# Gates of the first batch read into all partitions from DRAM, and the values' bias added to the turned outputs, in a fused attention and expert layer

### What is the reference?

```python
x = x + attention(layernorm(x))       # 16 heads of 64; q, k, v and output have biases
x = x + experts(layernorm(x))

# attention
v = (jnp.einsum('bnd,ed->bne', y, Wv) + bv).reshape(b_s, n, H, D_V).transpose(0, 2, 1, 3)
...
out = jnp.einsum('bhqk,bhkd->bhqd', softmax(q k^T * scale), v)
out = jnp.einsum('bne,de->bnd', out, Wo) + bo

# experts: 2 shared and 16 routed, of 64 hidden values; 4 of the 16 have a gate other than 0
up_s = jnp.einsum('th,seh->tse', xt, shared_up)
shared = jnp.einsum('tse,she->th', gelu(up_s), shared_down)
probs = softmax(xt @ router_w.T)
topk_p, topk_i = jax.lax.top_k(probs, TOP_K)
gate = zeros_like(probs).at[arange[:, None], topk_i].add(topk_p)
up_r = jnp.einsum('th,reh->tre', xt, routed_up)
act = gelu(up_r) * gate[:, :, None]
routed = jnp.einsum('tre,rhe->th', act, routed_down)
```

### Which lines change?

Batch 0's turned gates (16 rows of 512, float32) are copied to SBUF by ScalarE, written to a DRAM tensor, and read back by 16 DMAs, each of which repeats one row over 64 partitions. `activate` reads batch 0's gates from there, and batch 0's eight spreading products go. Batch 1's stay. The low part of batch 0's gates goes. The values' bias is added by `o_hi` and `o_lo`; `weigh_bias`, the parts of the bias and `output_bias` go.

```diff
+            sp.wait_ge(S["row_ok"], 1)
+            sp.dma_start(gate_rows, gate_row[:, :]).then_inc(S["row_out"], 16)
+            sp.wait_ge(S["row_out"], 16)
+            for c in range(RC):
+                for h in range(2):
+                    sp.dma_start(gate_all[h * DH:(h + 1) * DH, c, :],
+                                 gate_rows[2 * c + h:2 * c + h + 1, :].broadcast_to([DH, N])).then_inc(gate_in[c], 16)
...
-                act.activation(oT_hi[:, x % 2, :], ps_m[:, 0, :], ACT.Copy).then_inc(S["oTh_ok"], 1)
+                act.activation(oT_hi[:, x % 2, :], ps_m[:, 0, :], ACT.Identity, bias=v_bias(x)).then_inc(S["oTh_ok"], 1)
...
+            def gate_rows_out():
+                act.wait_ge(S["gT"], 1)
+                act.activation(gate_row[:, :], ps_m[0:NE, 1, :], ACT.Copy).then_inc(S["row_ok"], 1)
...
                     if x == PAIRS + 7 and at == place["gate_row"]:
-                        gate_hi(0)
+                        gate_rows_out()
...
             def o_lo(x):
                 dve.wait_ge(S["oTh_ok"], x + 1)
-                nc.vector.tensor_tensor(oT_lo[:, x % 2, :], ps_m[:, 0, :], oT_hi[:, x % 2, :], ALU.subtract).then_inc(S["oTl_ok"], 1)
-
-
-            def output_bias():
-                dve.wait_ge(S["b_turned"], 1)
-                nc.vector.tensor_tensor(b_out[:, :], ps_m[:, 1, 0:1], b_col[:, 3 * PAIRS:3 * PAIRS + 1], ALU.add).then_inc(S["b_out_ok"], 1)
+                nc.vector.scalar_tensor_tensor(out=oT_lo[:, x % 2, :], in0=ps_m[:, 0, :], scalar=v_bias(x), in1=oT_hi[:, x % 2, :],
+                                               op0=ALU.add, op1=ALU.subtract).then_inc(S["oTl_ok"], 1)
...
-                    if x == PAIRS + 7 and at == place["gate_lo"]:
-                        gate_lo(0)
...
                 dve.wait_ge(S["gelu"], k + 1)
-                dve.wait_ge(S["gbc"], i + 1)
+                dve.wait_ge(*((gate_in[c - 1], 32) if b == 0 else (S["gbc"], c)))
                 if k >= 3:
                     dve.wait_ge(S["down"], k - 2)
-                nc.vector.tensor_tensor(a32[:, k % 3, :], gl[:, k % RING, :], ps_o[:, i % 2, :], ALU.mult).then_inc(S["act_ok"], 1)
+                nc.vector.tensor_tensor(a32[:, k % 3, :], gl[:, k % RING, :], gate_all[:, c - 1, :] if b == 0 else ps_o[:, i % 2, :], ALU.mult).then_inc(S["act_ok"], 1)
...
-            def weigh_bias():
-                pe.wait_ge(S["bv_ok"], 2)
-                for j in range(PAIRS):
-                    c, d = AT[("o", j)], ps_m[:, 1, 0:1]
-                    wait_weights(c)
-                    ins = three(d, w_hi[:, c, :], w_lo[:, c, :], bv_hi[:, j:j + 1], bv_lo[:, j:j + 1],
-                                start=j == 0, stop=j == PAIRS - 1)
-                ins.then_inc(S["b_turned"], 1)
...
-                if c > 0:
-                    if i >= 2:
+                if b > 0 and c > 0:
+                    if c >= 3:
                         pe.wait_ge(S["act_ok"], i - 1)
-                    mm(ps_o[:, i % 2, :], sel[:, c - 1, :], gateT[:, b, :], start=True, stop=True).then_inc(S["gbc"], 1)
+                    mm(ps_o[:, i % 2, :], sel[:, c - 1, :], gateT[:, :], start=True, stop=True).then_inc(S["gbc"], 1)
...
             turn_o()
-            pe.wait_ge(S["gTl_ok"], 1)
-            spread_gates(1)
-            spread_gates(2)
             up(4)
             out_proj(LAST)
             down(0)
             up(5)
-            spread_gates(3)
             turn_x1(1)
             down(1)
             up(6)
-            spread_gates(4)
             down(2)
             up(7)
-            spread_gates(5)
             down(3)
-            spread_gates(6)
             turn_ln(3)
             up(8)
             down(4)
-            spread_gates(7)
             route(1)
             down(5)
             up(9)
-            spread_gates(8)
             down(6)
             up(10)
             turn_gates(1)
```

More of the change, by code:

```diff
@@ L32 @@
               gates1=3, gates2=4, gates3=10, gates4=11, x1=0, stats0=1, stats1=2, stats2=6, ln=0,
-              ln_lo=0, diff=0, bias=0, small=10, gate_lo=2)
+              ln_lo=0, diff=0, small=10)
 PE_FIRST = dict(proj_k=14, proj_q=15, proj_v=None)
@@ L63, in weight_chunks, with preln_layer @@
     return order
-def preln_layer(nc, y, yT, w, b_cols, rwT, out):
+def preln_layer(nc, y, yT, w, b_cols, rwT, gate_rows, out):
     B, N, D = y.shape
@@ L84, in preln_layer @@
     POOL_GROUPS = tuple(range(2, len(groups)))
-    BIAS_PAIR = 4
     BIAS_WITH = 5
@@ L109, in preln_layer @@
         b_col = sb("b_col", [P, 3 * PAIRS + 1], F32)
-        bv_hi = sb("bv_hi", [P, PAIRS], BF16)
-        bv_lo = sb("bv_lo", [P, PAIRS], BF16)
-        b_out = sb("b_out", [P, 1], F32)
         y_tok = sb("y_tok", [P, B, NB, D], F32)
@@ L135, in preln_layer @@
         gates = sb("gates", [P, B, NB, NE], F32)
-        gateT = sb("gateT", [P, B, N], BF16)
+        gateT = sb("gateT", [P, N], BF16)
         vt = sb("vt", [P, 2, NB, H // 2, 2 * DH + 1], BF16)
@@ L145, in preln_layer @@
         oT_lo = sb("oT_lo", [P, 2, N], BF16)
+        gate_row = sb("gate_row", [NE, N], F32)
+        gate_all = sb("gate_all", [P, RC, N], F32)
         sel = sb("sel", [P, RC, P], BF16)
@@ L156, in preln_layer @@
         ps_m = pb("ps_m", [P, 2, N])
-        names = """ident selz gate_zero w_hi_ok w_lo_ok w_lo_pool warm_ok b_in rw_in rw_ok bv_ok b_turned b_out_ok
+        names = """ident selz gate_zero w_hi_ok w_lo_ok w_lo_pool warm_ok b_in rw_in rw_ok
             pinit var_ok ln_chain rstd_ok shift_ok xn_first xn_dve xn_ok xT xT_hi_ok xT_lo_ok x1T_in
@@ L162, in preln_layer @@
             x1_turned x1_ok logits diff_ok rexp_ok gate_chain gates_ok
-            gT gTh_ok gTl_ok up gelu gbc act_ok al_ok al_dve down out_ok stored""".split()
+            gT row_ok row_out gTh_ok gTl_ok up gelu gbc act_ok al_ok al_dve down out_ok stored""".split()
         S = {n: sem(n) for n in names}
         y_in = [sem(f"y_in{b}") for b in range(B)]
+        gate_in = [sem(f"gate_in{c}") for c in range(RC)]
         w_in = [sem(f"w_in{k}") for k in range(len(groups))]
@@ L175, in tokens, with v_bias @@
             return NB - 1 - kc
+        def v_bias(x):
+            col = 2 * PAIRS + x % PAIRS
+            return b_col[:, col:col + 1]
         def high(t):
@@ L304, in make_selection @@
                                             pattern=[[-2, RC], [-1, 2], [0, DH]], channel_multiplier=1).then_inc(S["selz"], 1)
-                nc.gpsimd.memset(gateT[:, :, :], 0.0).then_inc(S["gate_zero"], 1)
+                nc.gpsimd.memset(gateT[:, :], 0.0).then_inc(S["gate_zero"], 1)
             for x in range(X):
@@ L375, in route_exp, with gate_hi @@
                 act.activation(rx[:, :, 0:NE], rt[:, 0, :, :], ACT.Exp).then_inc(S["rexp_ok"], 1)
-            def gate_hi(b):
+            def gate_rows_out():
+                act.wait_ge(S["gT"], 1)
+                act.activation(gate_row[:, :], ps_m[0:NE, 1, :], ACT.Copy).then_inc(S["row_ok"], 1)
+            def gate_hi():
                 act.wait_ge(S["gate_zero"], 1)
-                act.wait_ge(S["gT"], b + 1)
-                act.activation(gateT[0:NE, b, :], ps_m[0:NE, 1 - b, :], ACT.Copy).then_inc(S["gTh_ok"], 1)
+                act.wait_ge(S["gT"], 2)
+                act.activation(gateT[0:NE, :], ps_m[0:NE, 0, :], ACT.Copy).then_inc(S["gTh_ok"], 1)
             def ln_norm(n, src):
@@ L410, in _ @@
             weights_hi(3)
-            act.activation(bv_hi[:, :], b_col[:, 2 * PAIRS:3 * PAIRS], ACT.Copy).then_inc(S["bv_ok"], 1)
             act.wait_ge(S["rw_in"], 16)
@@ L473, in _ @@
             gelu(10)
-            gate_hi(1)
+            gate_hi()
             for k in range(11, K_ALL):
@@ L589, in normalise, with gate_lo @@
                                             rden[:, :, :].unsqueeze(3).broadcast_to([P, 2, NB, DH]), ALU.mult).then_inc(S["o_ok"], 1)
[L591 to L594, removed]
+            def gate_lo():
+                dve.wait_ge(S["gTh_ok"], 1)
+                nc.vector.tensor_tensor(gateT[32:32 + NE, :], ps_m[0:NE, 0, :], gateT[0:NE, :], ALU.subtract).then_inc(S["gTl_ok"], 1)
             def o_lo(x):
                 dve.wait_ge(S["oTh_ok"], x + 1)
-                nc.vector.tensor_tensor(oT_lo[:, x % 2, :], ps_m[:, 0, :], oT_hi[:, x % 2, :], ALU.subtract).then_inc(S["oTl_ok"], 1)
-            def output_bias():
-                dve.wait_ge(S["b_turned"], 1)
-                nc.vector.tensor_tensor(b_out[:, :], ps_m[:, 1, 0:1], b_col[:, 3 * PAIRS:3 * PAIRS + 1], ALU.add).then_inc(S["b_out_ok"], 1)
+                nc.vector.scalar_tensor_tensor(out=oT_lo[:, x % 2, :], in0=ps_m[:, 0, :], scalar=v_bias(x), in1=oT_hi[:, x % 2, :],
+                                               op0=ALU.add, op1=ALU.subtract).then_inc(S["oTl_ok"], 1)
             def add_wo(x):
@@ L611, in add_wo @@
                 if x % PAIRS == BIAS_WITH:
-                    dve.wait_ge(S["b_out_ok"], 1)
```

(20 more changed lines are left out.)

### What did one profiled run look like?

How to read it: one execution, slowest core, us unless ns; L and a number is a source line. 1 busy time by engine, 2 the same in 40 slices (tenths; PEclk the granted TensorE clock), 3 DMA queues, 4 the chain that set the end, 5 groups by cost and what they waited for, 6 DMA issues and landing times.

```text
span 230.4 us, 6426 instructions; the slowest of 8 cores (228.3 to 230.5 us)
## 1 busy us (share of the span) xinstructions
PE 217.7 (94%) x2656; PEld 121.5 (53%) x2656; DVE 182.7 (79%) x301; ACT 136.9 (59%) x247; POOL 176.0 (76%) x176
## 2 busy tenths in 40 slices
PE   7888999999999999999999989999998999999993
PEld 2322466555656566566555555556555557444430
DVE  3496799997999797978979998888898736587464
ACT  2665866758775677576646564956464457538430
POOL 1399889897979798889899987877778964375551
PEclk9997999999999999999999999999999999999999
DMA  6891000000000000000000000000000000000011
GB/s 133 254 305 63 3 3 1 6 0 3 3 0 3 3 3 0 3 1 3 3 0 3 3 1 3 0 3 3 1 3 3 0 3 3 0 0 4 1 46 46
DMA packets 4109, 5.28 MB, mean 23 GB/s; under 512 B 624, under 2 KB 2288, under 8 KB 4080
## 3 DMA queue, kind: packets, MB, share of 16 engines
q1 hardware_dynamic: 3520, 4.72, 7.0%
q10 hardware_dynamic: 560, 0.15, 0.3%
HBM read 4.35 MB, written 0.52 MB: 21 GB/s over the span
## 4 chain that ended last, share of the span: by engine, by line
PE 63%; DVE 23%; issue 6%; ACT 5%; POOL 1%; POOLq 0%; DVEq 0%; ACTq 0%
PE ps_s L861 14%; DVE mx L577 8%; PE ps_o L853 5%; PE ps_o L854 5%; PE ps_o L855 5%; PE ps_z L826 4%; PE ps_m L786 4%; PE ps_m L790 3%; PE ps_m L787 3%; PE ps_s L869 3%; DVE o_sb L588 3%; PE ps_o L939 3%; PE ps_m L891 3%; ACT p L429 3%; DVE q_lo L565 2%
## 5 line engine op out<-in xcount | busy, mean ns | idle before, releaser
L313 POOL TENSOR_TENSOR p_lo<-p 128x512 bf16<-128x512 f32 x126 | 133.3, 1081 | 26.7 <-ACT p L429 26.7
L429 ACT ACTIVATE p<-ps_s 128x512 f32<-128x512 f32 x128 | 69.7, 594 | 57.6 <-PE ps_s L861 30.4
L577 DVE TENSOR_REDUCE mx<-ps_z 128x2 bf16<-128x1024 f32 x61 | 74.5, 1221 | 8.3 <-PE ps_z L826 8.1
L853 PE MATMUL ps_o<-vt,p 128*128 128x65 bf16 x512 | 56.2, 193 | 0.6 <-DVE o_sb L588 0.4
L853 PEld LDWEIGHTS ps_o<-vt,p 128*128 128x128 bf16 x512 | 47.6, 97 | 16.3 <-issue 5.2
L854 PE MATMUL ps_o<-vt,p 128*128 128x64 bf16 x512 | 56.2, 195 | 0.0
L855 PE MATMUL ps_o<-vt,p_lo 128*128 128x65 bf16 x512 | 55.8, 192 | 0.0
L854 PEld LDWEIGHTS ps_o<-vt,p 128*128 128x128 bf16 x512 | 47.7, 97 | 5.6
L855 PEld LDWEIGHTS ps_o<-vt,p_lo 128*128 128x128 bf16 x512 | 47.8, 99 | 0.0
L861 PE MATMUL ps_s<-q_hi,kt 64*128 64x512 bf16 x128 | 25.2, 391 | 2.5 <-ACT p L429 1.7
L861 PE MATMUL ps_s<-q_lo,kt 64*128 64x512 bf16 x128 | 24.6, 380 | 0.0
(11 more groups left out here) (158 smaller groups left out, 374.5 us busy)
## 6 DMA issues: line engine op xcount, KB each, us to landing
w<-w SPq DMA_DIRECT2D x12, 256.0 KB, 8.5
x1T<-yT SPq DMA_DIRECT2D x1, 512.0 KB, 9.8
outT<-o_st SPq DMA_DIRECT2D x4, 128.0 KB, 1.9
y_tok<-y SPq DMA_DIRECT2D x1, 256.0 KB, 10.0
y_tok<-y SPq DMA_DIRECT2D x1, 128.0 KB, 2.7
y_tok<-y ACTq DMA_DIRECT2D x1, 128.0 KB, 3.3
w<-w SPq DMA_DIRECT2D x1, 128.0 KB, 8.3
b_col<-b_cols ACTq DMA_DIRECT2D x1, 12.5 KB, 4.5
```

The source lines that it names most:

```text
L313: nc.gpsimd.tensor_tensor(p_lo[:, h, kc, :], p32[:, h, kc, :], p_hi(h, kc), ALU.subtract).then_inc(S["plo_ok"], 1)
L429: act.activation(p32[:, h, kc, :], ps_s[:, s % 2, :], ACT.Exp, scale=SCALE).then_inc(S["exp_ok"], 1)
L577: nc.vector.tensor_reduce(mx[:, x % 2, :, t], max_banks(x, t)[:, :, :], AX.X, ALU.max).then_inc(S["max_ok"], 1)
L853: mm(d, ph, vh, start=(kc == 0 and t == 0), stop=False, skip_group_check=True)
```

### How long did it take before?

| | |
|---|---|
| time, median of 3 runs | 232.39 us (231.91 to 232.68) |
| profiled execution: its time / span of its slowest core | 232.27 us / 230.5 us |
| granted TensorE clock of the 8 cores | 0.993 to 1.000 |
| TensorE busy | 217.7 us (94%) |
| VectorE busy | 182.7 us (79%) |
| ScalarE busy | 136.9 us (59%) |
| GpSimd busy | 176.0 us (76%) |
| chain that ended last: TensorE, VectorE, ScalarE | 63%, 23%, 5% |
| highest DMA rate in a fortieth of the span | 305 GB/s |
| `spread_gates` (L1063), 16 products of 512 columns | 379 ns each, 198.1 to 224.7 us |
| `weigh_bias`, 24 products of 1 column (L786, L787, L790) | 163 to 166 ns each, starts 73.5 to 74.1 us |
| multiply by gates (L721), 16, one operand in PSUM | 682 ns each |
| turned outputs, high part (L371, Copy) / keys with bias (L355, Identity) | 597 ns / 690 ns |
| turned outputs, low part (L598) / queries with bias, low part (L565) | 681 ns / 741 ns |
| batch 0's gate rows, high part (L380) | 184.71 us, 0.59 us long |

### What did the forecast say?

TensorE works nearly without a gap, but VectorE's stretch was taken to set the end; the terms -0.5 -0.4 +1.2 +0.3 summed to +0.6 us, giving 233.0 us, range 231.5 to 234.5 us.

### Faster or slower?

The edit hardly moved the run time (-0.38%).

The changed kernel takes 231.41 us (median of 9 runs, 230.62 to 231.77), the kernel before 232.16 us in the same comparison (9 runs): ratio 0.9962, 95% interval 0.9948 to 0.9976. It is faster by 0.6 to 1.2 us; the forecast was 233.0 us, 0.6 us slower.

The account below looks back on a forecast made before the run.

Parts of the forecast that it names:

- Bias products gone: Pair loop: the 24 one-column products of the bias leave TensorE, worth up to 0.65 us, counted as -0.5 us.
- Eight spreading products gone: Before the second batch's gates: TensorE is spared 1.7 us, but VectorE hardly rests there, so -0.4 us.
- Two operands in SBUF: First batch's multiplies, 202 to 211 us: reading both operands from SBUF makes VectorE wait for GpSimd, +1.2 us.
- The bound of 0.37 us a multiply: Five multiplies between 202 and 211 us: each at most 0.37 us longer, at most 1.9 us together, 1.2 us taken.
- Longer high and low parts of the turned outputs: ScalarE's copy 0.09 us and VectorE's subtraction 0.06 us longer: 0.15 us in the last pair, some 0.15 in the loop.
- Gates' rows there in time: Round trip through DRAM from 185.3 us: rows there near 197 us, ahead of the first multiply at 199.5 us.
- the change takes three things away: Opening of the count of savings, which priced the bias products at -0.5 us and the eight spreading products at -0.4 us.

### Why was the prediction wrong?

The main cause of the gain is two side effects that the change has on places outside its subject, in the attention's loop, and both are shorter collisions of VectorE with GpSimd, worth 0.42 us each. A 16-column subtraction of VectorE, the low part of the router's weights, no longer waits out an operation of GpSimd. And GpSimd clears half as much ahead of its low parts of the probabilities, and with these low parts a subtraction of VectorE beside them, the low part of the keys, ends sooner. With both put back and all else of the change kept, the kernel took 232.46 us, ratio to before 0.9999 (0.9982 to 1.0017), against 231.41 us and 0.9962 of the changed kernel. What the change does openly nearly cancels.

In what follows the loop is cut where VectorE first touches a pair's finished output; the experts' stretch is the one from the statistics of the turned sum to the second batch's gates.

The steps one by one, each with the term that was forecast:

- Bias products gone, -0.5 us. Right: the stretch that held them, in which TensorE waits for nothing, became 0.57 us shorter (12.01 to 11.44 us).
- Eight spreading products gone, -0.4 us and not their full 1.7 us, since VectorE has the stretch. Right in kind and a little small: with the multiplies reading PSUM and the products gone, the experts' stretch took 9.12 us against 9.48 us before (-0.36), and with only the gates' way changed and the bias products kept, the stretch in front of it took 5.24 us against 5.45 (-0.21): 0.57 us.
- Two operands in SBUF, +1.2 us. Right in kind, a little large: the experts' stretch took 10.08 us with both operands in SBUF, 9.12 us with one in PSUM, so 0.96 us. The bound of 0.37 us a multiply was too small, as one took 1.23 us instead of 0.68, but not all five met GpSimd; together they took 0.81 us more, and VectorE waited 0.30 us for a 4-column operation of GpSimd that was held in turn.
- Longer high and low parts of the turned outputs, +0.3 us. Right in kind, a little small: 688 and 748 ns instead of 597 and 681; +0.13 us in front of the last pair, +0.16 us behind it, and 0.15 us in three other pairs, 0.44 us.
- Gates' rows there in time. Right in effect, wrong in kind: I took the DMA rate as the limit, and 185.3 us and 7 us make 192.3, not the 197 us that I wrote. The 16 issues from one queue, 0.58 us each in the median, ran from 185.5 to 196.3 us, and with the median of 3.2 us to landing the last rows came near 199 us, an estimate; the first multiply started at 198.5 us. It needs only the first two of the 16, and no wait on them shows.
- The step that failed is "the change takes three things away": the list of what goes was not complete, and only two things were priced. The bias' low part (0.16 us of VectorE at 59 us) and half of the gates' memset (0.43 us of GpSimd at 122 us) went as well and stood in the sum at nothing. By the stretches they were worth 0.42 us each. The low part of batch 0's gates, 0.68 us of VectorE at 185.3 us, was left out too, and it was worth nothing: its stretch took 10.53 us in both kernels, and VectorE waited 4.63 us there for TensorE instead of 3.22.

With the terms as measured, the forecast's sum is -0.57 - 0.57 + 0.96 + 0.44 = +0.26 us, and with the two left out ones -0.6 us. The direction was lost in the 0.84 us that the sum didn't have.

How could a shift of 0.08 us be worth 0.42 us? The router weights' low part reads both operands in SBUF, as does GpSimd's split of weights. Before, the bias' low part stood 0.08 us ahead of it. Started 0.02 us ahead of that split it took 0.17 us; started 0.05 us behind it, 1.14 us, until the split ended. In the changed kernel, an otherwise useless subtraction of 8 columns put in front moved it behind the split again and made the stretch 11.28 us long instead of 10.86. With the full clearing put back alone, the keys' low part, which also reads both operands in SBUF, took 1.27 us instead of 0.84 and its stretch 11.43 us instead of 11.01; in six kernels it ended 6.57 or 6.58 us after GpSimd began its low parts, wherever it started.

The Trainium skill names this pair of engines: "SBUF — State Buffer", section "Who interferes with whom", states that a VectorE instruction with two SBUF inputs contends with a GpSimd instruction that reads SBUF and not with one that only writes it, and that one with at most one SBUF input outside the two-port modes doesn't. By that rule the multiplies of the first batch should suffer with the gates in SBUF and not with the gates in PSUM. The runs agree: up to 1.23 us against 0.68 us. Whether GpSimd's memsets, which only write, would have let them pass, no run here shows.

### What carries over to other kernels?

Price every instruction that a diff removes or shrinks, also the helpers in front of and behind its subject: a memset of GpSimd that was 0.43 us shorter was 0.42 us of the kernel here, because VectorE's next subtraction with both operands in SBUF ended with GpSimd's work behind the memset, and a cheap operation can decide whether the next one slips in ahead of another engine's or waits it out. An instruction of 0.68 us that went where VectorE waits for TensorE was worth nothing. Before taking work from the busiest engine, look at who holds the stretch: 1.7 us of TensorE were worth under 0.6 us, and moving the operand from PSUM to SBUF took more than that back (0.96 us), since VectorE and GpSimd then wait for each other. When a total moves by some tenths of a per cent, cut the run into stretches by a mark that repeats on every core; these repeated to 0.03 us, where whole runs of one kernel differed by 0.8 us and more.

### What was not expected of the hardware?

- The wait between VectorE and GpSimd goes both ways. GpSimd's operation on 4 columns took 1.42 us instead of 1.01 when VectorE's two-operand multiplies ran beside it, and one of its low parts 1.48 us instead of 1.04.
- Even 16 columns of VectorE can cost 1.14 us: here they ended with GpSimd's operation of 1.16 us. Started 0.07 us earlier against it, they took 0.17 us.
- Two megabytes arriving in SBUF while the engines worked (up to 201 GB/s in a fortieth of the span) left no mark on the attention's last stretch, from the second last pair's output to the last's: it took 7.39 us with only the gates' way changed and 7.40 us before.
- The cores' spans differ by their start. Cores of the changed kernel at a granted clock of 1.000 had 228.2 to 228.9 us, the one at 0.993 had 229.7 us; it was granted 0.95 from 10 to 20 us and 0.94 from 20 to 40 us, and full clock (2.4 GHz) after that, and from the first pair's output on its stretches were as long as those of the others. The slowest core sets the time.
